# Keys copied by ScalarE between two exponentials, and query features turned ahead of the value products, in a combined softmax and gated linear attention

**Profiler page.** How to read it: one execution, slowest core, us unless ns; L and a number is a source line. 1 busy time by engine, 2 the same in 40 slices (tenths; PEclk the granted TensorE clock), 3 DMA queues, 4 the chain that set the end, 5 groups by cost and what they waited for, 6 DMA issues and landing times. The chain is left out here.

```text
span 2824.5 us, 52828 instructions
## 1 busy us (share of the span) xinstructions
PE 2542.8 (90%) x16740; PEld 1728.0 (61%) x16740; DVE 1936.2 (69%) x4731; ACT 1553.6 (55%) x4655; POOL 1549.6 (55%) x2010
## 2 busy tenths in 40 slices
PE   3799999999999999999999999999975899978882
PEld 2566666666666666666666666666643355457761
DVE  5777767777776777777777767777745677647661
ACT  4566556656665566666566556656634243246661
POOL 3556556655655565565556456655511666646663
PEclk9899999999999999999999999999996999989996
DMA  4500000000000000000000000000002223249985
GB/s 171 189 1 16 3 29 1 16 31 1 2 16 31 1 16 31 2 1 16 31 1 16 8 25 1 2 31 1 1 17 93 99 68 122 86 144 257 271 223 148
DMA packets 65358, 156.80 MB, mean 56 GB/s; under 512 B 13367, under 2 KB 14647, under 8 KB 64256
## 3 DMA queue, kind: packets, MB, share of 16 engines
q1 hardware_dynamic: 48624, 132.91, 13.9%
q0 software_dynamic: 16384, 16.33, 3.2%
q10 hardware_dynamic: 80, 4.19, 0.4%
HBM read 120.31 MB, written 81.40 MB: 71 GB/s over the span
## 5 line engine op out<-in xcount | busy, mean ns | idle before, releaser
L412 ACT ACTIVATE prob<-score_ps,neg_max 128x512 f32<-128x512 f32 (+3 forms) x512 | 271.8, 531 | 276.1 <-DVE neg_max L575 246.6
L284 POOL TENSOR_TENSOR parts<-qk,rope 128x640 f32<-128x640 f32 x128 | 197.2, 1541 | 358.9 <-issue 302.3
L806 PE MATMUL out_ps<-prob_t,val 128*128 128x512 f32 (+3 forms) x1024 | 305.5, 441 | 26.0 <-ACT prob_t L418 24.0
L779 PE MATMUL score_ps<-kr_t,qr_t 128*128 128x512 f16 (+3 forms) x1536 | 284.8, 300 | 13.0 <-ACT prob L412 11.2
L583 DVE TENSOR_SCALAR prob<-prob,inv_sum 128x512 f32<-128x512 f32 (+3 forms) x512 | 273.5, 534 | 18.0
L806 PEld LDWEIGHTS out_ps<-prob_t,val 128*128 128x128 f32 x1024 | 185.1, 190 | 145.6 <-issue 62.4
L454 ACT ACTIVATE soft<-qk,neg_top 128x128 f32<-128x128 f32 x640 | 247.0, 387 | 5.6 <-DVE neg_top L597 2.1
L575 DVE TENSOR_REDUCE neg_max<-score_ps 128x1 f32<-128x512 f32 (+3 forms) x512 | 236.8, 482 | 7.2 <-PE score_ps L781 1.0
L313 POOL TENSOR_TENSOR decay<-keys 128x512 f32<-128x512 f32 x128 | 134.1, 1047 | 166.7 <-DVE keys L625 166.7
L852 PE MATMUL qkv_ps<-wq_high,x_t_high 128*128 128x512 f16 x512 | 195.8, 382 | 15.8 <-DVE wkv_low L523 15.8
L324 POOL TENSOR_TENSOR k_dec<-decay,keys 128x32 f32<-128x32 f32 (+3 forms) x512 | 165.3, 354 | 68.8 <-ACT decay L470 68.8
(11 more groups left out here) (281 smaller groups left out, 7761.6 us busy)
## 6 DMA issues: line engine op xcount, KB each, us to landing
held_expert_w<-in_L_ffn_W_gate_dram SPq DMA_DIRECT2D x32, 512.0 KB, 5.0
held_expert_w<-in_L_ffn_W_up_dram SPq DMA_DIRECT2D x32, 512.0 KB, 6.8
held_expert_w<-in_L_ffn_W_down_dram SPq DMA_DIRECT2D x32, 512.0 KB, 7.7
rows<-const_empty_dram SPq DMA_DIRECT2D x1, 10560.0 KB, 39.4
e_xg<-rows SPq DMA_DIRECT2D x32, 330.0 KB, 4.5
x_in<-_attn_hidden_states_dram SPq DMA_DIRECT2D x8, 1024.0 KB, 5.4
x_acc<-_attn_hidden_states_dram SPq DMA_DIRECT2D x8, 1024.0 KB, 5.5
x<-x_acc SPq DMA_DIRECT2D x8, 1024.0 KB, 4.3
```

Of the source, the lines that this page charges most:

```text
L284: nc.gpsimd.tensor_tensor(parts[:, 1, :].rearrange("p (h d) -> p h d", d=HALF), qk[:].rearrange("p (h d) -> p h d", d=HALF), rope[:, i, 1: ...
L412: nc.scalar.activation(prob[:, i % 2, 0:w], score_ps[i % 2][:, 0:w], ACT.Exp, bias=neg_max[:, j:j + 1], accum_out=row_sum[:, j:j + 1]).the ...
L779: nc.tensor.matmul(score_ps[i % 2][:, 0:w], qr_t[p][:, q_, h, i * P:(i + 1) * P], kr_t[p][:, k_, 0:w], start=(n == 0), stop=False)
L806: nc.tensor.matmul(out_ps[:, j * P:SEQ], val[p][:, j, :], prob_t[:, j, j * P:SEQ], start=(j == 0), stop=False, skip_group_check=True)
```

**Old kernel.**

| what | value |
| --- | --- |
| median of 3 runs | 2831.75 us (2829.55 to 2834.02) |
| profiled execution | 2826.91 us, span of its instructions 2824.5 us |
| granted TensorE clock, mean | 0.970 of full speed |
| TensorE busy | 2542.8 us, 90% of the span |
| VectorE busy | 1936.2 us, 69% |
| ScalarE busy | 1553.6 us, 55% |
| GpSimd busy | 1549.6 us, 55% |

**Reference program.**

```python
q, k, v = h @ Wq, h @ Wk, h @ Wv          # 16 query heads, 4 key/value heads, 128 wide
qs, ks = softmax(q), softmax(k)           # over the 128 features
gl = log_sigmoid(k) / 16                  # the gate is made of the keys
S = S * exp(gl_t) + ks_t * v_t            # a scan over the tokens
o_gla = qs_t . S
y = causal_softmax(rope(q) @ rope(k).T * 128**-0.5) @ v
o = (0.5 * y + 0.5 * o_gla) @ Wo
```

**Modification.** ScalarE takes over the copy of the turned keys from VectorE: a new function `turned_keys` does it together with the high part of the keys, placed between the exponential of tile 1 and the copy of the turned probabilities of tile 2; in the tail it stands ahead of `turned`. `turned` then begins with `span`, without a wait for the keys. VectorE's `decays` goes, and its low part of the keys waits for `span` as well, since the transposes that come next overwrite what `span` reads. On TensorE `products` and `linear` are each cut in two, and the transposes of the queries' softmax features stand between the query products and the value products; the state's update stays behind the value products.

```diff
--- before.py
+++ after.py
@@ -455,14 +455,18 @@
                                                bias=neg_top[:, h:h + 1], accum_out=tot[:, h:h + 1])
                 ins.then_inc(exps_ready, 1)
 
+            def turned_keys(a, p, i):
+                act.wait_ge(keys_turned, a + 1)
+                act.wait_ge(k_dec_ready, a)
+                nc.scalar.copy(keys[:], tr_ps[0][:, P:3 * P]).then_inc(keys_copied, 1)
+                nc.scalar.activation(kr_t[p][:, 0, i * P:(i + 1) * P], tr_ps[0][:, 0:P], ACT.Copy,
+                                     scale=float(DH) ** -0.5).then_inc(kr_high_ready, 1)
+
             def turned(a, ua, p, i):
-                act.wait_ge(keys_copied, a + 1)
                 act.wait_ge(k_rest_ready, (NT - 1) * ua + i)
                 act.wait_ge(q_in_ready, (NT - 1) * ua + max(i - 1, 0))
                 act.wait_ge(state_ready, (NT - 1) * ua + i)
                 nc.scalar.activation(span[:], tr_ps[0][:, 2 * P:4 * P], ACT.Exp).then_inc(span_ready, 1)
-                nc.scalar.activation(kr_t[p][:, 0, i * P:(i + 1) * P], tr_ps[0][:, 0:P], ACT.Copy,
-                                     scale=float(DH) ** -0.5).then_inc(kr_high_ready, 1)
                 act.wait_ge(queries_turned, a + 1)
                 nc.scalar.copy(qr_t[p][:, 0, :, i * P:(i + 1) * P],
                                tr_ps[1][:].rearrange("p (h t) -> p h t", t=P)).then_inc(qr_high_ready, 1)
@@ -480,6 +484,9 @@
                     if c is not None:
                         past(c, s, 3)
                         exponent(c, s, 1)
+                    if prepare and s:
+                        turned_keys(NT * ua + s - 1, p, s - 1)
+                    if c is not None:
                         past(c, s, 2)
                         exponent(c, s, 0)
                     if prepare and s:
@@ -502,6 +509,7 @@
                     else:
                         split_high(STAGES + s)
                 if prepare:
+                    turned_keys(NT * ua + NT - 1, p, NT - 1)
                     turned(NT * ua + NT - 1, ua, p, NT - 1)
                 if more and g == KV - 3:
                     root(b + 1)
@@ -619,14 +627,10 @@
                 nc.vector.tensor_tensor(soft[:, G * DH:QK], soft[:, G * DH:QK], inv_tot[:, G:G + 1].to_broadcast([P, DH]),
                                         ALU.mult).then_inc(soft_key_ready, 1)
 
-            def decays(a):
-                dve.wait_ge(keys_turned, a + 1)
-                dve.wait_ge(k_dec_ready, a)
-                nc.vector.tensor_copy(keys[:], tr_ps[0][:, P:3 * P]).then_inc(keys_copied, 1)
-
             def turned_low(a, i, p):
                 t = slice(i * P, (i + 1) * P)
                 dve.wait_ge(kr_high_ready, a + 1)
+                dve.wait_ge(span_ready, a + 1)
                 nc.vector.scalar_tensor_tensor(out=kr_t[p][:, 1, t], in0=tr_ps[0][:, 0:P], scalar=float(DH) ** -0.5,
                                                in1=kr_t[p][:, 0, t], op0=ALU.mult, op1=ALU.subtract).then_inc(kr_t_ready, 1)
                 dve.wait_ge(qr_high_ready, a + 1)
@@ -692,7 +696,6 @@
                         row_max(c, s, 0)
                         normalise(c, s, 0)
                     if prepare and s:
-                        decays(NT * ua + s - 1)
                         turned_low(NT * ua + s - 1, s - 1, p)
                         apply_decays(NT * ua + s - 1, ua, s - 1, p)
                     if c is not None:
@@ -723,7 +726,6 @@
                     if c is None:
                         split_low(STAGES + s)
                 if prepare:
-                    decays(NT * ua + NT - 1)
                     turned_low(NT * ua + NT - 1, NT - 1, p)
                 if c is not None:
                     residual(c, b, g, PROJECTION[:2])
@@ -844,7 +846,7 @@
                 if h == G - 1:
                     ins.then_inc(projected, 1)
 
-            def products(a, ub, i, gn):
+            def query_products(a, ub, i, gn):
                 pe.wait_ge(x_t_ready, NT * (ub + 1))
                 pe.wait_ge(val_ready, a)
                 for d in range(DC):
@@ -853,6 +855,8 @@
                                                wq[w][:, d, gn * G * DH:(gn + 1) * G * DH],
                                                start=(d == 0 and m == 0), stop=(d == DC - 1 and m == 2))
                 ins.then_inc(q_done, 1)
+
+            def value_products(a, ub, i, gn):
                 for d in range(DC):
                     for m, (x_part, w) in enumerate(THREE):
                         ins = nc.tensor.matmul(qkv_ps[:, G * DH:G * DH + 2 * DH], x_t[x_part][:, d, i * P:(i + 1) * P],
@@ -884,13 +888,14 @@
                     ins = nc.tensor.transpose(tr_ps[1][:, h * P:(h + 1) * P], rot[:, h * P:(h + 1) * P], ident[:])
                 ins.then_inc(queries_turned, 1)
 
-            def linear(a, ua, i, p):
-                pe.wait_ge(keys_copied, a + 1)
+            def turn_softmax(a):
                 pe.wait_ge(kr_t_ready, a + 1)
                 pe.wait_ge(soft_query_ready, a + 1)
                 for h in range(G):
                     ins = nc.tensor.transpose(tr_ps[0][:, h * P:(h + 1) * P], soft[:, h * P:(h + 1) * P], ident[:])
                 ins.then_inc(soft_turned, 1)
+
+            def update(a, ua, i, p):
                 if i < NT - 1:
                     pe.wait_ge(qr_t_ready, a + 1)
                     pe.wait_ge(k_rest_ready, (NT - 1) * ua + i + 1)
@@ -922,7 +927,8 @@
                     scores(c, 0, 2, g)
                 for s in range(NT):
                     if prepare and s == 0:
-                        products(NT * ua, ub, 0, gn)
+                        query_products(NT * ua, ub, 0, gn)
+                        value_products(NT * ua, ub, 0, gn)
                     if c is not None:
                         turn_probs(c, s, 3)
                         scores(c, s, 1, g)
@@ -935,8 +941,10 @@
                         if held and s == 0:
                             project_held(c - 1, g - 1, (0,))
                     if prepare and s:
-                        products(NT * ua + s, ub, s, gn)
-                        linear(NT * ua + s - 1, ua, s - 1, p)
+                        query_products(NT * ua + s, ub, s, gn)
+                        turn_softmax(NT * ua + s - 1)
+                        value_products(NT * ua + s, ub, s, gn)
+                        update(NT * ua + s - 1, ua, s - 1, p)
                     if c is not None:
                         if s < G - 1:
                             scores(c, s + 1, 3, g)
@@ -962,7 +970,8 @@
                     project_first(c, g, PROJECTION[1:2])
                     project_last(c, g, PROJECTION[:2])
                 if prepare:
-                    linear(NT * ua + NT - 1, ua, NT - 1, p)
+                    turn_softmax(NT * ua + NT - 1)
+                    update(NT * ua + NT - 1, ua, NT - 1, p)
                 if c is not None:
                     project_first(c, g, PROJECTION[2:3])
                     project_last(c, g, PROJECTION[2:3])
```

**Effect.** The edit saved 0.68% of the run time.

The changed kernel took 2808.89 us (median of 4 runs, 2807.47 to 2809.5), the kernel before beside it 2830.65: ratio 0.9932, 95% interval 0.9917 to 0.9948. So the change is faster by 17 to 22 us; 2815 with a range of 2806 to 2828 was forecast. The profiled execution took 2808.7 (span 2806.3), 18.2 less than that of before.

A forecast was written before the change was run, and what follows sets the result against it. TensorE, 97% busy in the attention stretch, was taken as the bound, with gaps from VectorE's late maximum. 24 x 0.62 + 7 x 0.2 = 16.3 us from the median 2831.75 gave 2815, range 2806 to 2828.

The forecast's parts named there:

- Where the time was: Attention stretch: the loop L870 to L870 is 0.62 to 0.65 longer in s = 2, VectorE reaching the maximum 0.68 late.
- step 2: Middle step s = 2 of a preparing unit: falls from 13.67 to 13.05 us, gain 0.62.
- Keys on ScalarE: Keys' copy and scaled copy behind ScalarE's exponential: 0.45 us, bounds 0.4 to 0.74, covered by 1.22 us of idle time.
- Differences earlier: GpSimd starts the differences after L337 at 1078.43 instead of 1080.47, taking 1.41 us; decay done near 1081.1 instead of 1082.65.
- The added wait for `span`: VectorE, ahead of the low keys: costs nothing; low keys ready about 1080.36, 0.42 us in hand before the transposes.
- The moved transposes: TensorE: 1.31 us earlier, ahead of twelve value products, without a wait; the later value products were costed at nothing.
- the kinds of units: Attention stretch: 24 units at 0.62 us each, all in s = 2, and 7 normalising units at 0.2 each.
- The head: Head unit: later value products may cost up to 3 x 0.60, earlier copies may give as much: 0.
- From the profiled execution to the median: Whole kernel: profiled execution lay 4.8 us under the median 2831.75, so 2810.6 for it became 2815.5 for the median.
- Not there: Rival, VectorE's maximum: stays late through the decay or state product; 6 us at most, 2826 to 2832; chance 0.14.
- Slower: low keys late: Rival, TensorE ahead of the transposes: stopped 0.5 us in 93 steps by late low keys, about 2862; chance 0.08.
- More: Rival, VectorE's run to L619: also shorter, so L870 waits no more, 19.3 us more gained, 2796; chance 0.05.

The follow-up runs named there:

- the keys alone: Changed kernel with the transposes back behind the value products, against the kernel before: 2818.69 us, ratio 0.9973; run again 2821.92 us, 0.9982.
- the one run on it: Changed kernel with the transposes behind the value products in the head unit alone, against the kernel before: 2805.16 us, ratio 0.9924.
- the second comparison: The changed kernel run again, unaltered, against the kernel before: 2809.97 to 2826.89 us, ratio 0.9938.
- order alone: Kernel before with TensorE's new order and low keys waiting for `span`, keys' copy left on VectorE: 2870.62 us, ratio 1.0156 to the kernel before.
- added work: Changed kernel with five needless VectorE instructions ahead of the low keys, against the kernel before: 2868.01 us, ratio 1.0144.
- the two tries to shorten VectorE's run: Changed kernel with VectorE's gate product ahead of the normalisations, or ahead of GpSimd's rotation: 2828.44 and 2823.98 us, ratios 1.0007 and 0.9988 to the kernel before.

**Why the prediction was right.**

- **Where the time was:** right. The loop from L870 to L870 and VectorE's lateness of 0.68 in step 2 were the thing; both steps are 13.05 now, the maximum is 0.04 behind its scores, attend's waits fell to 8, and the turning's waits stayed.
- **Keys on ScalarE,** 0.45 for the pair: from 1068.29 to 1068.55 + 0.30 is 0.56, within the bounds of 0.4 to 0.74 and covered.
- **Differences earlier,** from L337's end: right (1.41 forecast, 1070.65 - 1069.24 = 1.41). The decay came 4.41 behind the turning, 4.59 was worked out.
- **The added wait for `span`:** nothing in the middle steps. The low keys were ready at 1071.06, 0.54 ahead of the transposes' 1071.60; 0.42 was worked out. The 128-wide normalisation wasn't held (0.28).
- **The moved transposes:** 4.27 behind the turning, as worked out. The state ends at 1074.12, before the scores at 1074.43, so it did not limit the maximum; the gain was the full 0.62.
- **The term that was mis-sized: the kinds of units.** All units but the normalising ones were costed as the one read. The row-statistics units (`g` = 1) were late in all three steps, and gave 0.95 each; the keys alone give the 0.14, 0.05 and 0.13 of that. The normalising units gave 0.43, not 0.2: besides the 0.21 of step 2 there were 0.22 in step 3, which was costed at nothing, and that also comes with the keys alone. Together 7 x 0.33 + 7 x 0.23 = 3.9 us, the difference between 16.3 and 20.2.
- **The head** was costed at nothing; it took 2.0 more in one trace and 3.8 in the other, and the one run on it doesn't put this down to the order of the transposes. The two misses partly cancel: 2810.6 was forecast for the profiled execution, 2808.7 came. That the second comparison's 16.9 us lie so near the 16.3 of the sum is in part luck.
- **From the profiled execution to the median:** 2815.5 was 6.6 us above the 2808.89 that came, and most of that is this step. It carried over the 4.8 us by which the profiled execution of before lay under its median; that of the changed kernel lies at its median.
- **The rivals.** "Not there" holds in `g` = 2 alone, where the scaled queries still wait for the decay and step 2 stays at 13.62. "Slower: low keys late" did not come, but its mechanism is real, and dearer than worked out: 0.6 us a step instead of 0.5, 41 to 43 us above the kernel before instead of 30, when the keys are late by order alone or by added work. "More" did not come; the turning's waits stayed, and the two tries to shorten VectorE's run went the wrong way.
- The Trainium skill, page "SBUF — State Buffer", section "Who interferes with whom", says that the order of issue decides which of VectorE and GpSimd blocks on the shared ports. The two kernels with the gate moved agree (550 to 806 or 925 ns), and the head's differences too (1.05 to 2.51).

**What to carry to other kernels.**

In a loop over several engines, find the step that is longer than its neighbour and the one instruction that is late there, then count what has to be earlier at once: here the keys' copy and the place of the transposes were two halves, of which, in the stretch, one alone gave 4 to 5 us and the other alone cost 42. Cut the steps by kind of unit before multiplying one step's gain by their number. An instruction of 0.2 us that is moved forward can push another out of its place between two instructions of a neighbouring engine; look at the durations of all that follow it, not at its own alone.

**What was unexpected.**

How VectorE and GpSimd hold each other up is part of the length of this loop: a shift of about 0.2 us changes one normalisation from 0.52 to 1.14 us, and with it steps 1 and 2 by 0.2. Head and rest differ between traces of one kernel (114.6 and 116.4; 769.6 and 767.8) by as much as many edits give, so the steps of the stretch told causes apart better than the whole time did. Why the granted clock falls to 0.73 where it does in the head, and why the first trace of the keys alone had 6.8 us less behind the attention, is open.
